# Two bias vectors folded into other operations, and GpSimd's products of the first round placed after a wait

## The chip, the cores and the metric

The kernel runs on one core of a Trainium2 chip. The metric is the device time of one execution in microseconds (us); three executions of the kernel before took 550.16, 551.51 and 554.98 us, so the median is 551.51.

## The reference, cut to what matters

The input `x` has 32 batches of 128 tokens with 128 features. A graph attention network with four rounds runs first; a transformer block (attention with 16 heads, then a mixture of eight experts) follows and is not touched here. One round of the network, as the reference has it:

```
cmd = _lin(q_base, w_qt[t], b_qt[t])
xc = x_ctx * var_drop
pl = _lin(x_loc, w_pl, b_pl)
pc = _lin(xc, w_pc, b_pc)
x_joint = concatenate([x_loc, xc, pl * pc])
q = _lin(x_joint, w_q, b_q)
k = _lin(x_joint, w_k, b_k) * _lin(cmd, w_pk, b_pk)[:, None, :]
v = _lin(x_joint, w_v, b_v) * _lin(cmd, w_pv, b_pv)[:, None, :]
for i in range(n_types):
    s = (q @ w1)[:, :, None] + (k @ w2)[:, None, :]
    edge_score = edge_score + where(adj == i, s, 0.0)
e = where(edge_score > 0, edge_score, ALPHA * edge_score)
prob = softmax(where(adj_pos, e, -9e15))
message = einsum('bij,bjd->bid', prob, v)
x_ctx = _lin(concatenate([xc, message]), w_mu, b_mu)
```

Two facts of this are used by the change. The weights `prob` of a row sum to one, so a constant added to every `v` (its bias `b_v`, times the command's factor) is the same constant added to the message. And a score is a sum of a query part and a key part, so a constant of the query part (`b_q @ w1`, one number for each of the four edge types) can as well stand in the key part.

## The kernel before, in words

All 4096 tokens stay on the chip. The work goes in groups of four batches (512 tokens), eight groups to a round, four rounds: 32 steps, numbered s = 8t + g. The first round and the last are written out; rounds two and three are a hardware loop over the round (`rounds`), with the eight groups written out inside it. In the loop an operand that belongs to a round is addressed through a register. Each engine runs its own list in the written order; semaphores tie the lists together.

A step passes through these stations. PE forms the values and the eight score columns of a group in one accumulation (`v_product`, L931, L936, L941) from the context and from `plpc`, the product of local and context projections. VectorE adds the part that comes from `x` alone (`qkx`, filled once) and splits the columns in three bf16 parts (`score_columns`, `score_parts`, L1524 to L1539), and brings the values out (`v_last_out`, `v_others_out`, L1544, L1548). GpSimd places the parts (`place`, L606, L608). PE turns them (`turn_parts`), adds the penalties that forbid the wrong edge types (`penalties`, L960) and multiplies (`score_products`, L968), which raises `t_done`. VectorE takes the maximum over the four types (`scores_out`, L1564), then row maximum, leaky slope and shift (L1569 to L1573). ScalarE takes the exponentials (`exps`, L2088), VectorE the inverse of their sum (`inverse`, L1578), ScalarE the probabilities (`probabilities`, L2097). PE turns these (`turn`, L976), ScalarE copies them (`probabilities_out`, L2073), PE forms the messages (`message`, L983), ScalarE copies each batch's message with the command's factor as a scale column (`message_out`, L2079), and PE adds messages and context (`update_context`, `update_message`, L1019). ScalarE copies the new context (`context`, L2117) and GpSimd multiplies it by the mask (`masked_context`, L641). The stations of several groups run interleaved: at step s PE turns the probabilities of group s + 1, forms the values of group s + 4 and the scores of group s + 3.

In the first round the context is the same for every token, so `plpc` is formed by GpSimd alone: a one-input operation on the mask (`first_context`, L578) and a product with the local projection (`first_locals`, L586), each over 128x512 elements; together they are `first_products`. GpSimd also adds the value bias to the values of each group (`add_bias`, L597, 128x512), and VectorE's copies of the values wait for that (`vx_ready`). The buffer `plpc` has two halves, used in turn. VectorE compares the edge types to make the penalties (`penalties_of`, L1479, eight operations of 128x2048 elements, spread over the first seven groups); `ctx_t` holds the edge types until then, so the first masked context waits for the last penalty.

The query bias comes by a matmul of its own (L902) and a copy to `qbias` (L1497); `query_key_bias` then adds it to `qkx` (L1506), adds the key bias (L1509), and for the first round the parts that come from the initial context (L1513). The key bias is a matmul of ones with `bk_w2` (L899), which VectorE forms from `ck_w2` (L1463). SP's queue holds the weights, inputs and row vectors, in the order of the code, and later the padding of the sorted rows, which waits for GpSimd's memsets of `pad_row` (L635).

Of the kernel before, what the change touches and what calls it, by code (L numbers as in the profile page):

```python
# [16 lines left out]
GB = 4  # L17
# [15 lines left out]
def _columns():  # L33
    at = 0
    for name, n in (("bias", 24), ("fside", B), ("qin", D), ("qt", T_ITER * D), ("pk", D), ("pv", D),
# [10 lines left out]
                                    "qt3", "init", "iq", "ik", "ln1g", "ln1b", "bo"))}  # L46
# [3 lines left out]
         "ln2g": (524, 652), "ln2b": (652, 780), "gate": (780, 792), "bv": (792, 920)}  # L50
NR = 920
# [61 lines left out]
def build(nc, x, xT, adj, mask, weights, rowvecs, consts, ids, w1, w2, b2, out):  # L113
# [3 lines left out]
    with ExitStack() as ctx:  # L117
        def sb(name, shape, dt=F32):
            return ctx.enter_context(nc.sbuf_tensor(name, shape, dt))

        def sem(name):
            return ctx.enter_context(nc.semaphore(name))
# [74 lines left out]
        cv = sb("cv", [128, T_ITER, B])  # L197
        bq_w1 = sb("bq_w1", [128, TYPES])
        query_fold = sb("query_fold", [128, 3, TYPES])
        qbias = sb("qbias", [128, TYPES])  # L200
# [148 lines left out]
        def fillers(t):  # L349
# [6 lines left out]
        (z_chain, cmd_ready,          ckw2_ready, bqw1_ready, setup_mm, fold_ready,          kbias_ready, qbias_ready, consts_ready, wx_ready, wv_const) = (sem(n) for n in (  # L356
             "z_chain", "cmd_ready",
             "ckw2_ready", "bqw1_ready", "setup_mm",
             "fold_ready", "kbias_ready", "qbias_ready",
# [19 lines left out]
        CMD_MM, PK_MM, PV_MM, QUERY_MM, KBIAS_MM, QBIAS_MM, FIRST_MM = 1, 2, 3, 5, 8, 9, 10  # L379
# [157 lines left out]
        def _(pool):  # L537
# [8 lines left out]

            pool.wait_ge(S("u_out"), 1)
# [40 lines left out]
            def first_products(g):  # L588
                first_context(g)
                first_locals(g)  # L590

            def add_bias(g):

                pool.wait_ge(vx_even, g + 1)
                pool.wait_ge(vx_odd, g + 1)
                bs = slice(g * GB, (g + 1) * GB)
                pool.tensor_tensor(vx[:, bs, :], vx[:, bs, :], R("bv").unsqueeze(1).broadcast_to([128, GB, D]), ALU.add)\  # L597
                    .then_inc(S("vx_ready"), 1)

# [12 lines left out]
            first_products(0)  # L612
            pool.wait_ge(in_bv, 16)
            add_bias(0)
            first_context(1)
            pool.wait_ge(S("spread_ready"), 3 + TYPES)
            place(0)
            first_locals(1)
            add_bias(1)
            pool.wait_ge(v_done, 1)  # L620
            key_columns(0, 2)
            first_products(2)
            place(1)
            add_bias(2)
            pool.wait_ge(v_done, 2)
            key_columns(0, 3)
            first_products(3)
            place(2)
            add_bias(3)
            pool.wait_ge(v_done, 3)  # L630
            key_columns(0, 4)
            place(3)
            first_products(4)
            add_bias(4)
# [8 lines left out]
            def step(t, g):  # L643
                s = t * G + g
                if ahead(t, g, 5):
                    pool.wait_ge(v_done, s + 4)
                    key_columns(*after(t, g, 5))
                if opens(s) and opens(s + 5):
                    first_products(s + 5)
                if ahead(t, g, 4):  # L650
                    place(s + 4)
                if opens(s) and opens(s + 5):
                    add_bias(s + 5)
                if not closing(t):
                    pool.wait_ge(t_done, s + 4)
                    if isinstance(s, int) and s == 0:
                        pool.wait_ge(pen_done, 2 * TYPES)
                    masked_context(s, t, g)
# [181 lines left out]
        def _(pe):  # L840
# [60 lines left out]
            pe.wait_ge(bqw1_ready, 1)  # L901
            pe.matmul(PC0[:, 0:TYPES], C("ones"), bq_w1[:, :], start=True, stop=True).then_inc(setup_mm, 1)  # L902
# [119 lines left out]
            pe.wait_ge(qbias_ready, 1)  # L1022
# [415 lines left out]
        def _(dve):  # L1438
# [24 lines left out]
            dve.tensor_scalar(bk_w2[:, :], ck_w2[:, :, :].rearrange("p a i -> p (a i)"), bias("k"), None, ALU.mult)\  # L1463
# [18 lines left out]
            def biases():  # L1482

                dve.wait_ge(setup_mm, KBIAS_MM)
                dve.tensor_copy(kbias[:, 1:T_ITER, :, :].rearrange("p t b i -> p (t b i)"),
                                PT0[:, :, :].rearrange("p a n -> p (a n)")[:, D:GT]).then_inc(kbias_ready, 1)
                dve.wait_ge(S("first_ready"), 1)
                columns_of = W("maskt", 0, B).unsqueeze(2).broadcast_to([128, B, TYPES])
                dve.tensor_tensor(key_first.rearrange("p (b i) -> p b i", i=TYPES), columns_of,
                                  key_rows.rearrange("p (b i) -> p b i", i=TYPES), ALU.mult).then_inc(S("qk_first"), 1)  # L1490
                dve.tensor_tensor(query_first.rearrange("p (b i) -> p b i", i=TYPES), columns_of,
                                  query_rows.unsqueeze(1).broadcast_to([128, B, TYPES]), ALU.mult).then_inc(S("qk_first"), 1)
                dve.wait_ge(S("qk_first"), 1)
                dve.tensor_tensor(kbias[:, 0, :, :].rearrange("p b i -> p (b i)"), PT0[:, 0, :], key_first, ALU.add)\
                    .then_inc(kbias_ready, 1)
                dve.wait_ge(setup_mm, QBIAS_MM)
                dve.tensor_copy(qbias[:, :], PC0[:, 0:TYPES]).then_inc(qbias_ready, 1)  # L1497

            def query_key_bias(ga, gb, more):

                dve.wait_ge(vx_even, gb)
                dve.wait_ge(vx_odd, gb)
                dve.wait_ge(qbias_ready, 1)
                dve.wait_ge(kbias_ready, 2)
                bs = slice(ga * GB, gb * GB)
                dve.tensor_tensor(qkx[:, bs, :, 0:TYPES], qkx[:, bs, :, 0:TYPES],  # L1506
                                  qbias[:, :].unsqueeze(1).unsqueeze(1).broadcast_to([128, (gb - ga) * GB, T_ITER, TYPES]),
                                  ALU.add).then_inc(S("qkx_ready"), 1)
                dve.tensor_tensor(qkx[:, bs, :, TYPES:QK], qkx[:, bs, :, TYPES:QK],  # L1509
                                  kbias[:, :, bs, :].rearrange("p t b i -> p b t i"), ALU.add).then_inc(S("qkx_ready"), 1)  # L1510
                dve.wait_ge(S("qk_first"), 2)
                dve.wait_ge(S("qkx_ready"), more + 1)
# [73 lines left out]
            query_key_bias(0, 2, 0)  # L1586
            dve.wait_ge(S("qkx_ready"), 3)
            columns(0, 0, 0)
            dve.wait_ge(S("vx_ready"), 1)
# [3 lines left out]
            query_key_bias(2, 4, 3)  # L1593
            penalties_of(0, 2)
            columns(1, 0, 1)
            dve.wait_ge(S("vx_ready"), 2)
            v_out(1, 1)
            penalties_of(0, 3)
            dve.wait_ge(S("qkx_ready"), 6)
            scores_out(0)  # L1600
            columns(2, 0, 2)
            dve.wait_ge(S("vx_ready"), 3)
# [5 lines left out]
            dve.wait_ge(S("vx_ready"), 4)  # L1608
            v_out(3, 3)
            query_key_bias(4, G, 6)  # L1610
            inverse(1)
            dve.wait_ge(S("qkx_ready"), 9)

            def step(t, g):
                s = t * G + g
                tn, n = after(t, g, 4)
                if ahead(t, g, 2):
                    scores_out(s + 2, (s, g) if closing(t) and conditioned(g) else None)
                if isinstance(s, int) and s == 0:
                    penalties_of(1, 1)  # L1620
                if ahead(t, g, 4):
                    columns(s + 4, tn, n)
                    if opens(s + 4):
                        dve.wait_ge(S("vx_ready"), s + 5)
# [387 lines left out]
        def _(act):  # L2012
# [121 lines left out]
            exps(1)  # L2134
            message_out(0, 0, 0)
# [189 lines left out]
def layouts(a):  # L2325
# [8 lines left out]
    for n, v in (("qin", c["b_qin"]), ("pl", c["b_pl"]), ("pc", c["b_pc"]), ("q", c["b_q"]), ("k", c["b_k"]),  # L2334
# [3 lines left out]
                 ("ln1b", f["ln1_b"])):  # L2338
# [11 lines left out]
                              f["ln2_b"], f["b_group"], f["b_expert"].reshape(-1), c["b_v"]]).reshape(1, NR)  # L2350
# [13 lines left out]
```

## Time and profile before

| | |
|---|---|
| median of the runs shown | 551.51 us |
| profiled execution, its own time | 553.61 us |
| its span, first to last instruction | 551.8 us |
| mean granted clock of PE | 0.976 of full speed |
| PE busy | 493.1 us, 89% |
| VectorE (DVE) busy | 418.1 us, 76% |
| ScalarE (ACT) busy | 382.1 us, 69% |
| GpSimd (POOL) busy | 276.6 us, 50% |

Busy shares are of the span. The rounds of the network lie between about 20 and 270 us; what follows is the transformer block. PEld is the loading of weights into PE, which overlaps its matmuls. A line number is a line of the kernel; the names behind an operation are the tensors it writes and reads, and `room_w`, `room_v` and `room_p` are large buffers cut into many parts, so that different things share these names.

### The profile page before, as it was taken

What the parts mean: (1) busy time and instruction counts of PE and PEld (TensorE: products, weight loads), DVE (VectorE), ACT (ScalarE), POOL (GpSimd) and SP (SyncE); (2) the same over time, 40 slices, a digit from 0 to 9 for tenths busy, and PEclk for the clock granted to TensorE, in tenths of its full rate; (3) what the DMA queues carried; (4) which work ended last, traced back from release to release, by engine and by line L of the source; (5) the groups of instructions that cost most, each with busy time, mean ns of one, the idle gap of its engine ahead of it and who ended that gap; (6) DMA issues with size and microseconds to landing.
All of it is one profiled execution on the core that took longest, in us unless ns stands there. A gap on an engine that the chain in (4) does not pass through costs nothing. (4 is left out here: it accounts for less than half of the span.)

```text
span 551.8 us, 15046 instructions
## 1 busy us (share of the span) xinstructions
PE 493.1 (89%) x4987; PEld 339.7 (62%) x4987; DVE 418.1 (76%) x1160; ACT 382.1 (69%) x1155; POOL 276.6 (50%) x477
## 2 busy tenths in 40 slices
PE   5998799999999999999999999999998887687870
PEld 3765467777776777765455555656565576676860
DVE  3589988888888888998655777878888776566562
ACT  3567688888888888778467686777786665475660
POOL 0495652222222222119144456878887586455443
PEclk9999999999999999999999999999999999799796
DMA  8700999999999700501400000011051154233310
GB/s 349 305 4 1 245 269 258 276 275 265 260 267 261 195 0 0 153 2 76 153 2 3 2 1 13 31 41 51 21 203 40 41 123 142 79 111 89 96 48 8
DMA packets 49957, 65.66 MB, mean 119 GB/s; under 512 B 2510, under 2 KB 45523, under 8 KB 48737
## 3 DMA queue, kind: packets, MB, share of 16 engines
q1 hardware_dynamic: 47104, 58.42, 39.2%
q0 software_dynamic: 2784, 6.37, 3.3%
q8 instruction: 38, 0.62, 0.5%
q14 instruction: 31, 0.25, 0.2%
HBM read 21.04 MB, written 44.19 MB: 118 GB/s over the span
## 5 line engine op out<-in xcount | busy, mean ns | idle before, releaser
L1668 DVE TENSOR_REDUCE nm<-SC 128x8 f32<-128x1024 f32 x64 | 75.4, 1219 | 30.5 <-PE SC L1139 29.9
L2181 ACT ACTIVATE room_p<-ST 128x512 f32<-128x512 f32 (+1 forms) x96 | 64.2, 739 | 35.9 <-PE ST L1158 35.8
L1564 DVE TENSOR_REDUCE room_w<-SC 128x512 f32<-128x2048 f32 x32 | 73.0, 2282 | 1.0 <-PE SC L968 1.0
L606 POOL TENSOR_TENSOR spread<-parts,units 128x48 bf16<-128x48 bf16 x32 | 8.8, 276 | 124.5 <-DVE parts L1539 124.5
L2088 ACT ACTIVATE room_w<-room_w,shift 128x128 f32<-128x128 f32 x128 | 49.8, 390 | 19.4 <-DVE shift L1573 19.4
L835 POOL DMA_INDIRECT out<-room_v x39 | 38.3, 982 | 37.5 <-DVE room_v L2004 25.2
L2079 ACT ACTIVATE room_w<-ST,cv 128x128 f32<-128x128 f32 x128 | 36.4, 365 | 18.4 <-PE ST L983 18.4
L983 PEld LDWEIGHTS ST<-room_w 128*128 128x128 f32 x256 | 33.1, 191 | 14.2 <-issue 13.0
L2097 ACT ACTIVATE room_w<-room_w,inv 128x128 f32<-128x128 f32 x128 | 41.0, 407 | 0.1
L719 POOL DMA_INDIRECT sorted_rows<-room_w,slot_i x32 | 33.4, 1044 | 15.1 <-issue 12.7
L936 PE MATMUL ST<-room_w 128*128 128x136 f32 x256 | 40.2, 279 | 0.0
L1152 PE MATMUL ST<-room_v,room_w 32*128 32x512 f32 x256 | 36.5, 638 | 3.2 <-DVE room_w L1657 1.5
L641 POOL TENSOR_TENSOR ctx_t<-room_w 128x512 f32<-128x512 f32 x24 | 30.5, 1270 | 14.3 <-PE SC L968 12.0
L1178 PE MATMUL SC<-room_p,room_w 128*32 128x128 f32 x1024 | 35.3, 276 | 1.5 <-issue 0.6
L727 POOL TENSOR_TENSOR room_v<-room_w,cst 128x512 f32<-128x512 f32 x28 | 28.9, 1042 | 13.2 <-PE SC L1139 11.3
L1139 PE MATMUL SC<-room_v,room_w 32*128 32x512 f32 x256 | 35.5, 617 | 0.0
L936 PEld LDWEIGHTS ST<-room_w 128*128 128x128 f32 x256 | 34.5, 190 | 1.0 <-issue 1.0
L983 PE MATMUL ST<-room_w 128*128 128x128 f32 x256 | 34.1, 276 | 0.9 <-issue 0.9
L1019 PE MATMUL ST<-room_w,w 128*128 128x512 f32 x64 | 32.8, 594 | 0.0
L1178 PEld LDWEIGHTS SC<-room_p,room_w 128*32 128x32 f32 x1024 | 26.4, 109 | 7.0 <-issue 1.7
L931 PE MATMUL ST<-room_w,ctx_t 128*128 128x136 f32 x192 | 30.1, 279 | 0.0
L2283 ACT ACTIVATE room_v<-SC 128x128 f32<-128x128 f32 x39 | 10.6, 271 | 27.2 <-PE SC L1431 14.8
(312 smaller groups left out, 1354.0 us busy)
## 6 DMA issues: line engine op xcount, KB each, us to landing
sorted_rows<-w SPq DMA_DIRECT2D x8, 4290.0 KB, 41.9
room_v<-sorted_rows SPq DMA_DIRECT2D x39, 130.0 KB
x_t<-xT SPq DMA_DIRECT2D x2, 1024.0 KB, 8.1
ctx_t<-adj SPq DMA_DIRECT2D x1, 2048.0 KB, 17.0
biased_rows<-room_w SPq DMA_DIRECT2D x2, 1024.0 KB, 4.3
room_w<-biased_rows SPq DMA_DIRECT2D x8, 256.0 KB
room_w<-mask SPq DMA_DIRECT2D x1, 1536.0 KB, 20.0
w<-weights SPq DMA_DIRECT2D x1, 1356.0 KB, 8.7
```

What stands on the lines that cost most here:

```text
L835: pool.indirect_dma_start(out, bass.IndirectOffsetOnAxis(ap=number, axis=0), fin[:, t % OUTS, :], None, bounds_check=TOK - 1, oob_is_err=F ...
L936: mm = pe.matmul(V[:, b, 0:D + QK], plpc[:, g % 2, b * N:(b + 1) * N], w_v[:, g % 2, b, 1, :], start=opens(s) and b in (0, 3), stop=not op ...
L983: mm = pe.matmul(M[:, b, :], v_s[:, g % 4, b, :], prob_t[:, b, :], start=True, stop=True)
L1139: mm = pe.matmul(SC[:, r, :], q_s[at, g % 2, b * N:(b + 1) * N], k_m[at, g % 2, :, b * N:(b + 1) * N], start=True, stop=True)
L1152: pe.matmul(ST[:, r, :], k_s[at, g % 2, b * N:(b + 1) * N], q_m[at, g % 2, :, b * N:(b + 1) * N], start=True, stop=False)
L1178: mm = pe.matmul(OT[STRIP * j:STRIP * (j + 1), half * N:(half + 1) * N], v_a[:, g % 2, b, at:at + STRIP], ex[:, v % 2, r, i * N:(i + 1) * ...
L1564: dve.tensor_reduce(logit[:, :, :], SC[:, :, :].rearrange("p b (i m) -> p b m i", i=TYPES), AX_X, ALU.max)\
L1668: dve.tensor_reduce(nm[:, v % 2, 2 * PER_R * pair:2 * PER_R * (pair + 1)], SC[:, 2 * pair:2 * pair + 2, :].rearrange("p r (i n) -> p (r i) ...
L2079: op = act.activation(msg_s[:, b * N:(b + 1) * N], M[:, b, :], ACT.Copy, scale=scale)
L2088: op = act.activation(expo[:, b, :], leaky[:, b, :], ACT.Exp, bias=shift[:, b:b + 1], accum_out=total[:, b:b + 1])
L2097: op = act.activation(prob[:, b, :], expo[:, b, :], ACT.Copy, scale=inv[:, b:b + 1])
L2181: act.activation(ex[:, v % 2, first:last, :], ST[:, first:last, :], ACT.Exp)\
```

## The change

The value bias leaves the values: GpSimd's `add_bias` goes, with the waits on `vx_ready`. GpSimd forms `bv_cv` once, the bias times the command's factor of every round and batch, and ScalarE's message copy adds it as a bias column beside its scale column, with Identity in the place of Copy. The bias itself moves from the row vectors to a column of the weights.

The query bias leaves `qkx`: its matmul, its copy and the three additions go, and VectorE's `bk_w2` takes it in, in one operation more complex than before.

GpSimd's list of the first round is written anew. The one-input operations come earlier, where the buffer half allows it. The long products (`first_locals`) of group 2 and later wait for the scores of a group (`t_done`), that is for the point at which VectorE begins the maximum over types; the ones of groups 3 and 4 wait for an inverse too, the ones of group 5 and later for the values of the group before (`v_evac`).

```
@@ set-up on GpSimd, before its wait for the query fold
+            pool.wait_ge(in_w, 16)
+            pool.wait_ge(cmd_ready, CV_OUT)
+            pool.tensor_tensor(bv_cv[:, :, :].rearrange("p t b -> p (t b)"), cv[:, :, :].rearrange("p t b -> p (t b)"),
+                               bias("bv").broadcast_to([128, T_ITER * B]), ALU.mult).then_inc(S("bvcv_ready"), 1)
@@ GpSimd, first round
-            first_products(0)
-            pool.wait_ge(in_bv, 16)
-            add_bias(0)
-            first_context(1)
+            def beside_scores(s):
+                if s > 0:
+                    pool.wait_ge(inv_done, s)
+                pool.wait_ge(t_done, s + 1)
+            first_context(0)
+            first_locals(0)
+            first_context(1)
+            first_locals(1)
             place(0)
-            first_locals(1)
-            add_bias(1)
-            pool.wait_ge(v_done, 1)
             key_columns(0, 2)
-            first_products(2)
+            first_context(2)
             place(1)
-            add_bias(2)
             key_columns(0, 3)
-            first_products(3)
+            first_context(3)
+            beside_scores(0)
+            first_locals(2)
             place(2)
-            add_bias(3)
             key_columns(0, 4)
+            first_context(4)
+            beside_scores(1)
+            first_locals(3)
             place(3)
-            first_products(4)
-            add_bias(4)
+            first_context(5)
+            beside_scores(2)
+            first_locals(4)
...
@@ GpSimd, every step
-                if opens(s) and opens(s + 5):
-                    first_products(s + 5)
                 if ahead(t, g, 4):
                     place(s + 4)
-                if opens(s) and opens(s + 5):
-                    add_bias(s + 5)
+                if opens(s) and opens(s + 6):
+                    first_context(s + 6)
+                if opens(s):
+                    pool.wait_ge(v_evac, 2 * (s + 5))
                 if not closing(t):
                     pool.wait_ge(t_done, s + 4)
+                if opens(s) and opens(s + 5):
+                    first_locals(s + 5)
+                if not closing(t):
                     masked_context(s, t, g)
@@ PE
-            pe.wait_ge(bqw1_ready, 1)
-            pe.matmul(PC0[:, 0:TYPES], C("ones"), bq_w1[:, :], start=True, stop=True).then_inc(setup_mm, 1)
...
-            pe.wait_ge(qbias_ready, 1)
@@ VectorE
-            dve.tensor_scalar(bk_w2[:, :], ck_w2[:, :, :].rearrange("p a i -> p (a i)"), bias("k"), None, ALU.mult)\
+            dve.wait_ge(bqw1_ready, 1)
+            dve.scalar_tensor_tensor(bk_w2[:, :].rearrange("p (a i) -> p a i", i=TYPES), ck_w2[:, :, :], bias("k"),
+                                     bq_w1[:, :].unsqueeze(1).broadcast_to([128, T_ITER * B, TYPES]), ALU.mult, ALU.add)\
...
-                dve.tensor_copy(qbias[:, :], PC0[:, 0:TYPES]).then_inc(qbias_ready, 1)
...
-                dve.tensor_tensor(qkx[:, bs, :, 0:TYPES], qkx[:, bs, :, 0:TYPES],
-                                  qbias[:, :].unsqueeze(1).unsqueeze(1).broadcast_to([128, (gb - ga) * GB, T_ITER, TYPES]),
-                                  ALU.add).then_inc(S("qkx_ready"), 1)
...
-            dve.wait_ge(S("vx_ready"), 1)
@@ ScalarE
-                    op = act.activation(msg_s[:, b * N:(b + 1) * N], M[:, b, :], ACT.Copy, scale=scale)
+                    added = bv_cv[:, bass.ds(t, 1), g * GB + b:g * GB + b + 1].rearrange("p t b -> p (t b)")
+                    op = act.activation(msg_s[:, b * N:(b + 1) * N], M[:, b, :], ACT.Identity, scale=scale, bias=added)
...
+            act.wait_ge(S("bvcv_ready"), 1)
             message_out(0, 0, 0)
```

## Rows read from the trace of the kernel before

**Rows 1.** Windows: bounds, us, busy of PE, PEld, DVE, ACT, POOL, clock, DMA, GB/s
```profile
60.00:80.00 20.00, 17.13 (x140) 11.67 (x138) 18.46 (x30) 13.87 (x44) 12.38 (x17) 1.00 1.09 261
...
100.00:120.00 20.00, 20.00 (x174) 13.82 (x173) 17.03 (x38) 16.33 (x57) 6.13 (x12) 1.00 1.10 276
```
**Rows 2.** Timeline, PE, rounds one to three: start us, us, operation, count, idle before
```profile
106.16 0.86 PE L931 MATMUL ST<-room_w,ctx_t 128*128 128x136 f32 x6
...
133.29 0.60 PE L976 MATMUL ST<-cst,room_w 128*128 128x128 f32 x4
133.73 0.86 PE L931 MATMUL ST<-room_w,ctx_t 128*128 128x136 f32 x6
```
**Rows 3.** Timeline, VectorE, first round
```profile
17.63 0.42 DVE L462 COPY room_v<-SC 128x256 f32<-128x256 f32 x1 [3.01 <-PE SC L865]
...
34.27 1.28 DVE L1530 CAST parts<-qk 128x32 bf16<-128x32 f32 x1
...
39.10 2.29 DVE L1564 TENSOR_REDUCE room_w<-SC 128x512 f32<-128x2048 f32 x1 [1.03 <-PE SC L968]
...
59.52 3.43 DVE L1479 TENSOR_SCALAR room_p<-ctx_t 128x2048 bf16<-128x2048 int32 x2
62.87 2.28 DVE L1564 TENSOR_REDUCE room_w<-SC 128x512 f32<-128x2048 f32 x1
...
83.11 2.29 DVE L1564 TENSOR_REDUCE room_w<-SC 128x512 f32<-128x2048 f32 x1
```
**Rows 4.** Groups by shape, VectorE, 20 to 84 us: count, busy us, mean ns, idle
```profile
L1570 DVE SCALAR_TENSOR_TENSOR room_w<-room_w 128x512 f32<-128x512 f32 x6 | 5.7, 958 | 0.0
...
L1530 DVE CAST parts<-qk 128x32 bf16<-128x32 f32 x8 | 2.9, 364 | 0.3
L1506 DVE TENSOR_TENSOR room_w<-room_w,qbias 128x128 f32<-128x128 f32 x2 | 2.7, 1339 | 0.5 <-ACT room_w L464 0.5
L1537 DVE CAST parts<-res 128x32 bf16<-128x32 f32 x8 | 2.4, 300 | 0.3
```
**Rows 5.** Timeline, GpSimd, first round
```profile
34.24 1.27 POOL L586 TENSOR_TENSOR room_w<-room_w,room_v 128x512 f32<-128x512 f32 x1
...
59.45 1.27 POOL L597 TENSOR_TENSOR room_v<-room_v,rowv 128x512 f32<-128x512 f32 x1
```
**Rows 6.** Timeline, ScalarE, in the loop
```profile
130.74 1.14 ACT L2079 ACTIVATE room_w<-ST,cv 128x128 f32<-128x128 f32 x4 [0.75 <-PE ST L983]
131.76 1.28 ACT L2097 ACTIVATE room_w<-room_w,inv 128x128 f32<-128x128 f32 x4
```
**Rows 7.** Timeline, PE's weight loads, outside the loop and in it
```profile
105.42 0.14 PEld L976 LDWEIGHTS ST<-cst,room_w 128*128 128x128 f32 x1 [0.36 <-ACT room_w L2097]
...
133.09 0.56 PEld L976 LDWEIGHTS ST<-cst,room_w 128*128 128x128 f32 x4 [0.47 <-ACT room_w L2097]
```
**Rows 8.** Groups by shape, ScalarE, 0 to 240 us
```profile
L2079 ACT ACTIVATE room_w<-ST,cv 128x128 f32<-128x128 f32 x108 | 30.7, 366 | 16.6 <-PE ST L983 16.6
...
L2073 ACT ACTIVATE room_w<-ST 128x512 f32<-128x512 f32 x28 | 16.6, 591 | 1.8 <-PE ST L976 1.8
L2117 ACT ACTIVATE room_w<-ST,w 128x512 f32<-128x512 f32 x24 | 16.5, 687 | 3.5 <-POOL ctx_t L641 3.3
...
L2020 ACT ACTIVATE ck<-ST,w 128x128 f32<-128x128 f32 x1 | 0.4, 368 | 1.4 <-PE ST L873 1.4
```
**Rows 9.** Instructions of line 2079, ScalarE's sequencer: ns min/median/max, first and last start
```profile
L2079 ACTq FUSED_REGOPS  x64: 46/46/60, 116.9 to 220.8; - x64
```
**Rows 10.** Timeline, PE, first round and last round
```profile
45.79 0.86 PE L936 MATMUL ST<-room_w 128*128 128x136 f32 x6
...
48.20 0.66 PE L976 MATMUL ST<-cst,room_w 128*128 128x128 f32 x4 [0.43 <-ACT x_t L2049]
...
71.19 0.66 PE L976 MATMUL ST<-cst,room_w 128*128 128x128 f32 x4
...
264.22 0.66 PE L976 MATMUL ST<-cst,room_w 128*128 128x128 f32 x4 [0.20 <-ACT room_w L2097]
```

More of the change, by code:

```diff
@@ L45 @@
 BIAS = {n: i for i, n in enumerate(("qin", "pl", "pc", "q", "k", "mu", "cb", "pk", "pv", "qt0", "qt1", "qt2",
-                                    "qt3", "init", "iq", "ik", "ln1g", "ln1b", "bo"))}
+                                    "qt3", "init", "iq", "ik", "ln1g", "ln1b", "bo", "bv"))}
 NW_FIRST = WCOLS["wk"][0]
 RCOLS = {"iv": (0, 128), "bo": (128, 256), "bog": (256, 268), "ln1g": (268, 396), "ln1b": (396, 524),
-         "ln2g": (524, 652), "ln2b": (652, 780), "gate": (780, 792), "bv": (792, 920)}
-NR = 920
+         "ln2g": (524, 652), "ln2b": (652, 780), "gate": (780, 792)}
+NR = 792
 HEADS = 16
@@ L197, in build @@
         cv = sb("cv", [128, T_ITER, B])
+        bv_cv = sb("bv_cv", [128, T_ITER, B])
         bq_w1 = sb("bq_w1", [128, TYPES])
         query_fold = sb("query_fold", [128, 3, TYPES])
-        qbias = sb("qbias", [128, TYPES])
         qk = sb("qk", [128, GB, QK])
@@ L355, in build @@
             "in_w", "in_w2", "in_x", "in_x2", "in_adj", "in_mask", "in_rest", "in_c", "in_bv"))
-        (z_chain, cmd_ready,          ckw2_ready, bqw1_ready, setup_mm, fold_ready,          kbias_ready, qbias_ready, consts_ready, wx_ready, wv_const) = (sem(n) for n in (
+        (z_chain, cmd_ready,          ckw2_ready, bqw1_ready, setup_mm, fold_ready,          kbias_ready, consts_ready, wx_ready, wv_const) = (sem(n) for n in (
              "z_chain", "cmd_ready",
              "ckw2_ready", "bqw1_ready", "setup_mm",
-             "fold_ready", "kbias_ready", "qbias_ready",
+             "fold_ready", "kbias_ready",
              "consts_ready", "wx_ready", "wv_const"))
@@ L377, in S @@
             return sems[name]
-        CMD_MM, PK_MM, PV_MM, QUERY_MM, KBIAS_MM, QBIAS_MM, FIRST_MM = 1, 2, 3, 5, 8, 9, 10
+        CMD_MM, PK_MM, PV_MM, QUERY_MM, KBIAS_MM, FIRST_MM = 1, 2, 3, 5, 8, 9
         FOLD_MM = (4, 6, 7)
@@ L586, in first_locals @@
                 pool.tensor_tensor(plpc[:, g % 2, :], plpc[:, g % 2, :], pl_t[:, cols], ALU.mult).then_inc(plpc_done, 1)
[L588 to L598, printed above, removed]
             def place(s):
@@ L1495, in biases, with query_key_bias @@
                     .then_inc(kbias_ready, 1)
-                dve.wait_ge(setup_mm, QBIAS_MM)
-                dve.tensor_copy(qbias[:, :], PC0[:, 0:TYPES]).then_inc(qbias_ready, 1)
-            def query_key_bias(ga, gb, more):
+            def query_key_bias(ga, gb):
                 dve.wait_ge(vx_even, gb)
                 dve.wait_ge(vx_odd, gb)
-                dve.wait_ge(qbias_ready, 1)
                 dve.wait_ge(kbias_ready, 2)
                 bs = slice(ga * GB, gb * GB)
-                dve.tensor_tensor(qkx[:, bs, :, 0:TYPES], qkx[:, bs, :, 0:TYPES],
-                                  qbias[:, :].unsqueeze(1).unsqueeze(1).broadcast_to([128, (gb - ga) * GB, T_ITER, TYPES]),
-                                  ALU.add).then_inc(S("qkx_ready"), 1)
                 dve.tensor_tensor(qkx[:, bs, :, TYPES:QK], qkx[:, bs, :, TYPES:QK],
@@ L1511, in query_key_bias @@
                 dve.wait_ge(S("qk_first"), 2)
-                dve.wait_ge(S("qkx_ready"), more + 1)
                 dve.tensor_tensor(qkx[:, bs, 0, 0:TYPES], qkx[:, bs, 0, 0:TYPES],
@@ L1585, in _ @@
             biases()
-            query_key_bias(0, 2, 0)
-            dve.wait_ge(S("qkx_ready"), 3)
+            query_key_bias(0, 2)
+            dve.wait_ge(S("qkx_ready"), 2)
             columns(0, 0, 0)
-            dve.wait_ge(S("vx_ready"), 1)
             v_out(0, 0)
@@ L1592, in _ @@
             penalties_of(0, 1)
-            query_key_bias(2, 4, 3)
+            query_key_bias(2, 4)
             penalties_of(0, 2)
             columns(1, 0, 1)
-            dve.wait_ge(S("vx_ready"), 2)
             v_out(1, 1)
             penalties_of(0, 3)
-            dve.wait_ge(S("qkx_ready"), 6)
+            dve.wait_ge(S("qkx_ready"), 4)
             scores_out(0)
             columns(2, 0, 2)
-            dve.wait_ge(S("vx_ready"), 3)
             v_out(2, 2)
@@ L1607, in _ @@
             columns(3, 0, 3)
-            dve.wait_ge(S("vx_ready"), 4)
             v_out(3, 3)
-            query_key_bias(4, G, 6)
+            query_key_bias(4, G)
             inverse(1)
-            dve.wait_ge(S("qkx_ready"), 9)
+            dve.wait_ge(S("qkx_ready"), 6)
             def step(t, g):
@@ L1622, in step @@
                     columns(s + 4, tn, n)
-                    if opens(s + 4):
-                        dve.wait_ge(S("vx_ready"), s + 5)
                     v_last_out(s + 4, n)
@@ L2337, in layouts @@
                  ("iq", f["in_proj_b"][:D]), ("ik", f["in_proj_b"][D:2 * D]), ("bo", f["out_proj_b"]), ("ln1g", f["ln1_g"]),
-                 ("ln1b", f["ln1_b"])):
+                 ("ln1b", f["ln1_b"]), ("bv", c["b_v"])):
         cols[:, BIAS[n]] = v
@@ L2349, in layouts @@
     rowvecs = np.concatenate([f["in_proj_b"][2 * D:], f["out_proj_b"], np.zeros(LOGITS, np.float32), f["ln1_g"], f["ln1_b"], f["ln2_g"],
-                              f["ln2_b"], f["b_group"], f["b_expert"].reshape(-1), c["b_v"]]).reshape(1, NR)
+                              f["ln2_b"], f["b_group"], f["b_expert"].reshape(-1)]).reshape(1, NR)
     return {"xT": np.ascontiguousarray(a["x"].transpose(2, 0, 1).reshape(128, TOK)),
```

## The prediction

> **What bounds the kernel now.** I read the windows first: in the middle of the rounds PE is busy 20.00 us of 20 at a granted clock of 1.00 (2.4 GHz), in the first round 17.13 of 20 while VectorE has 18.46 [rows 1]. So the first round (to about 83 us) hangs on VectorE and its partners, the later steps on PE, at 6.89 us each (the value product at 106.16 and the one of four steps later at 133.73 [rows 2]). What a change is worth is read in each stretch by itself.
>
> In the first round VectorE's timeline and groups show instructions far longer than their kind: the query bias addition of 128 elements 1.34 us, the two casts of 32 on average 0.36 and 0.30 where a lone one takes 0.18, one of them 1.28 [rows 3, 4]. GpSimd's row beside that cast says why: its product starts at 34.24 and runs 1.27, and the cast ends just behind it [rows 5]. The two engines hold each other up; the score reduction, which reads PSUM, stays near 2.29 beside GpSimd's work. Over the round I count some 7 us of such holding on VectorE, besides 3.1 us in the three additions that the change removes. But VectorE also waits: 1.03 us for PE ahead of the first reduction [rows 3].
>
> In the steady stretch the timelines show how thin the cover is. Message copies start at 130.74 on ScalarE, the four probabilities behind them end at 131.76 + 1.28 = 133.04 [rows 6], PE's weight load for the turn follows at 133.09 [rows 7], the turn at 133.29, the value product at 133.73 [rows 2], the next message copies a step later, at 130.74 + 6.89 = 137.63. That loop passes through ScalarE once a step.
>
> **The change, part by part.**
>
> *Query bias.* Removed: two matmuls (0.14 us of pitch), VectorE's copy (0.15), three additions (twice 1.34 [rows 4], and 0.41). Added: bk_w2 takes two tensors, 0.49 before and perhaps 0.7, near 11.8 us; VectorE then stands idle 3.01 before 17.63 [rows 3], which hides it. Without that cover it costs 0.2.
>
> *Value bias, GpSimd's side.* Eight additions of 1.27 (longer when held) go. One 128x128 product comes at about 11.5, in GpSimd's wait for the query fold, long before ScalarE needs it; without that cover some 0.4. VectorE's waits on vx_ready ended no idle time. The row vectors' transfer gets 64 KB smaller and nobody waits for it. The padding's memsets, hence the transfers that SP's queue holds for them, come some 1.5 us earlier; they run where PE is full [rows 1], so nothing.
>
> *Value bias, ScalarE's side.* 128 message copies turn from Copy with a per-partition scale into Identity with scale and bias: two columns read instead of one. No row has two. The price of one is in the rows: a 128x512 copy without any takes 591 ns, one with a bias column 687, so 96; and at 128 elements a scale column in Copy (366) and a bias column in Identity (368) come to the same [rows 8]. It is in the pitch too, since four message copies advance 1.02 us [rows 6], 0.255 each, always 0.11 less than one takes. Bounds for the second column: 0 (fetched along with the first) and 0.09 by these rows, with another 0.046 in the loop, where each copy has one register operation today [rows 9]. I take 0.09, as both kinds show the same price alone: 0.36 us a step. The Trainium skill, "ScalarE: Activation LUTs", section "What ACT_TABLE_LOAD costs", says that each such pointer operand adds about 93 ns; by it the four copies of a step would cost 0.37 more and the sum below would come out the same, whereas a single fetch for both would give 549.8. The rows agree with the rule for one operand (96 ns); none shows it for two.
>
> What the 0.36 does: a turn released by ScalarE has its value product 0.50 behind the load, 0.44 as here plus the 0.06 that the turn released at 71.19 takes longer (0.66 [rows 10] against 0.60 [rows 2]). In the loop that is 133.59 where PE came by itself at 133.73: slack 0.14. The chain is 2.30 on ScalarE + 0.05 + 0.50 + 3.90 from the value product to the next copies = 6.75; plus 0.36 it is 7.11, over PE's 6.89 by 0.22. In the unrolled steps the load comes at 105.42 [rows 7] and the value product at 106.16 [rows 2]: slack 0.24, over by 0.12. From 83 to 235 us there are 22 such steps, and 64 register operations at four copies a step [rows 9] put 16 of them in the loop: 16 x 0.22 + 6 x 0.12 = **+4.2 us**. In the last steps ScalarE's probabilities release a turn for which PE waits (264.22 [rows 10]) and a last message copy follows: 0.3 + 0.36 = **+0.7**.
>
> *GpSimd's order, first round.* This is a walk; each figure is an estimate from the durations in the rows.
> - Until the first reduction VectorE saves 1.2 at its addition and later the 1.1 of the cast, but the score columns wait for PE, which is only 0.15 earlier, and PE's own products for the local terms end near 37.6. So the first reduction starts at 38.5 against 39.10 [rows 3]: -0.6.
> - The products of groups 2 to 5 now wait for the scores; on GpSimd the placing and the key columns are queued behind, and PE's value product, then VectorE's columns, wait for them. Group 3's product waits for the second scores and the inverse, about 45.5, and ends at 46.8. PE's value product, at 45.79 before, starts 1.05 later, the turn at 48.20 [rows 10] 0.6 later; ScalarE's exponentials hang on it and VectorE's reciprocal on these, so the third reduction comes only 0.1 earlier.
> - From there to 62.87 VectorE never rests. Its casts lose 1.3 of holding (the other 1.1 was counted above). At the two penalties of 59.52 [rows 3] GpSimd's addition of 59.45 [rows 5] is gone, but group 6's one-input operation (0.77) and group 5's product come just there: the fourth scores are done by 58, so the wait for them holds nothing back. One hold of 0.6 and one of 1.1 replace one of 1.0. The fourth reduction comes at 62.4, -0.4, and the masked context behind it likewise.
> - Up to the seventh reduction two holds go that the scaled maximum shows (six take 958 ns on average, alone 680 [rows 4]: 1.7), while ScalarE's copies put 0.36 a step into the chain that then decides. 82.2 against 83.11 [rows 3]: **-0.9** (without the second column -1.7). Bounds: -2.9, if VectorE wins at the penalties and group 3's product costs nothing; +0.7, if only that delay reaches the path.
>
> Sum: -0.9 + 4.2 + 0.7 = +4.0. The profiled execution took 553.6 us (span 551.8), so 557.6 on its basis; the median of the runs shown is 551.5, 2.1 lower, and 551.5 + 4.0 = **555.5**.
>
> **Rivals.**
> 1. *The second column is free, so it gets faster.* Both columns are read together, PE stays the bound, the first round gives 1.7: 549.8. For it: no row has two columns, and ScalarE idles 0.75 before its message copies [rows 6]. Against: that idle time lies ahead of PE's message and cannot be drawn on, and each column alone has its price. It decides below 0.035 us per copy (a slack of 0.14 over four).
> 2. *The loop's register work, slower.* In the loop the bias column needs an offset of its own; a second 46 ns operation in every copy's pitch gives 0.54 a step, 7.29 against 6.89: 16 x 0.40 + 0.7 - 0.9 + 0.7 = +6.9, 558.4. For it: one such operation per copy today [rows 9]. Against: these copies follow each other closer than they are long, so that one is hidden.
> 3. *GpSimd's wait takes back the first round.* The value product of group 3 comes late and the products meet the penalties as the additions did; the round ends 0.7 later: 557.1. Against: the two holds at the scaled maximum surely go.
> 4. *The holding was dearer than I reckon.* The round gives 2.9, the copies cost as above: 553.5.
>
> **How the numbers follow.** Forecast 0.53, rival 1 0.20, rival 2 0.12, rival 3 0.09, rival 4 0.06. The predicted time is the forecast's 555.5. Its own range is 553.3 to 557.8: the round between -2.9 and +0.7, and the better part of a microsecond between runs. The whole range goes down to rival 1 and stops short of rival 2: 549.3 to 557.8, leaving out a third of rival 1, most of rival 2 and little else, 0.2 in all. One per cent, about what a measurement of this kernel can tell, is 5.5 us, so slower begins at 557.0: most of rival 2 (0.10), half of rival 3 (0.05), 0.06 of the forecast: 0.21. Faster than 546.0 takes rival 1 with far more gained in the first round: 0.02. Within 1%: 0.77.
>
> **What would show it.** Message copies of 0.45 us with a pitch of 0.345, turns released by ScalarE at every step, PE idle in the windows from 100 to 220, steps of 7.1 us: forecast. Copies of 0.37 and steps of 6.89: rival 1. Steps near 7.3 and copies further apart than they are long, in the loop alone: rival 2. The seventh reduction later than 83.1: rival 3; before 81: rival 4. Products beside the reductions at groups 2 to 4 but among the penalties at group 5, and casts back at 0.18, show the walk right. I am wrong in kind if steps lengthen while the copies do not.

## The result, and the profile after

The changed kernel takes **560.10 us** (median of 10 runs, 559.02 to 562.09) against 552.70 us for the kernel before (10 runs, 549.55 to 555.70): a ratio of 1.0139, 95% interval 1.0109 to 1.0168. The forecast was 555.5 us with a range up to 557.8, so the kernel is slower, as forecast, but by 7.4 us and not by 4. Four further executions of the changed kernel are on record that are not among the ten: 555.11, 559.21, 560.41 and, in a slower state of the chip, 565.02. The profiled execution took 560.41 us, span 558.5; before it was 551.8.

The middle rounds look much as forecast. Windows of the changed kernel (bounds, us, busy of PE, PEld, DVE, ACT, POOL, clock, DMA share, GB/s), to be held against [rows 1]:

```profile
60.00:80.00 20.00, 18.46 (x142) 12.61 (x143) 15.34 (x32) 16.79 (x54) 11.55 (x15) 1.00 1.09 274
100.00:120.00 20.00, 19.97 (x169) 12.98 (x168) 16.97 (x37) 16.87 (x56) 6.13 (x12) 1.00 1.10 280
```

PE does 169 matmuls in 20 us where it did 174. The page's group of the message copies (count, busy, mean ns, idle before), and then ScalarE's, the weight loads' and PE's timeline in the loop, against [rows 2, 6, 7, 8]:

```profile
L2068 ACT ACTIVATE room_w<-ST,bv_cv,cv 128x128 f32<-128x128 f32 x128 | 48.1, 455 | 23.8 <-PE ST L983 23.7
...
130.74 1.51 ACT L2068 ACTIVATE room_w<-ST,bv_cv,cv 128x128 f32<-128x128 f32 x4 [1.01 <-PE ST L983]
132.13 1.28 ACT L2086 ACTIVATE room_w<-room_w,inv 128x128 f32<-128x128 f32 x4
...
133.46 0.42 PEld L976 LDWEIGHTS ST<-cst,room_w 128*128 128x128 f32 x4 [0.85 <-ACT room_w L2086]
...
133.95 0.86 PE L931 MATMUL ST<-room_w,ctx_t 128*128 128x136 f32 x6
...
141.09 0.86 PE L931 MATMUL ST<-room_w,ctx_t 128*128 128x136 f32 x6
```

A copy with two columns takes 455 ns, with one 366. The four copies end 0.37 us later, the load of the turn waits 0.85 us for ScalarE where it waited 0.47, and from one value product to the next it is 7.14 us (133.95 to 141.09) where it was 6.89.

In the first round VectorE's timeline reads, against [rows 3]:

```profile
38.41 2.29 DVE L1558 TENSOR_REDUCE room_w<-SC 128x512 f32<-128x2048 f32 x1 [1.60 <-PE SC L968]
...
58.46 2.35 DVE L1480 TENSOR_SCALAR room_p<-ctx_t 128x2048 bf16<-128x2048 int32 x2
60.73 2.28 DVE L1558 TENSOR_REDUCE room_w<-SC 128x512 f32<-128x2048 f32 x1
...
81.96 2.29 DVE L1558 TENSOR_REDUCE room_w<-SC 128x512 f32<-128x2048 f32 x1
```

Up to here the sum comes out: the seventh reduction comes 1.15 us earlier than before, the last of the 32 at 259.34 where it was 255.36, that is 3.98 later, and the forecast's sum was 4.0. What it lacks lies behind the rounds, in the transformer block, which the change does not touch. Here are GpSimd and VectorE there before:

```profile
339.30 0.19 POOL L702 COPY room_w<-id_s 128x1 int32<-128x1 int32 x1 [0.72 <-PE ST L1158]
340.36 1.25 POOL L719 DMA_INDIRECT sorted_rows<-room_w,slot_i  x1 [0.87 <-issue]
...
340.22 2.36 DVE L1668 TENSOR_REDUCE nm<-SC 128x8 f32<-128x1024 f32 x2 [1.15 <-PE SC L1139]
345.51 2.36 DVE L1668 TENSOR_REDUCE nm<-SC 128x8 f32<-128x1024 f32 x2
```

and after the change:

```profile
343.63 0.19 POOL L704 COPY room_w<-id_s 128x1 int32<-128x1 int32 x1 [0.72 <-PE ST L1157]
346.94 1.25 POOL L721 DMA_INDIRECT sorted_rows<-room_w,slot_i  x1 [3.12 <-issue]
348.56 1.05 POOL L689 TENSOR_TENSOR rstd<-ve,cst 128x4 f32<-128x4 f32 x1
...
344.55 2.35 DVE L1656 TENSOR_REDUCE nm<-SC 128x8 f32<-128x1024 f32 x2 [1.15 <-PE SC L1138]
349.65 1.01 DVE L1724 SCALAR_TENSOR_TENSOR shift<-mv,rstd 128x4 f32<-128x4 f32 x1 [1.22 <-POOL rstd L689]
352.04 2.35 DVE L1656 TENSOR_REDUCE nm<-SC 128x8 f32<-128x1024 f32 x2
```

Ahead of one scatter of the sorted rows GpSimd stands still for 3.12 us, with nothing to wait for that the profile shows ("issue"); before it was 0.87. The standard deviation `rstd` behind the scatter is late, VectorE waits 1.22 us for it, and the two row-top reductions stand 7.49 us apart (344.55 to 352.04) instead of 5.29. The other pairs of the block keep their distances within 0.4 us (the largest difference, 0.36, is at the first pair, and every profile with two columns has it).

What happens in these 3 us is in the DMA view of the changed kernel, 343.8 to 346.9 (GB/s in 40 slices of 0.078 us, then the queues):

```profile
GB/s 0 0 0 0 0 0 0 0 0 0 0 0 106 0 0 0 0 0 0 0 0 0 0 0 0 0 0 0 0 0 0 0 0 0 0 0 0 0 211 0
...
q8 instruction: 1, 0.02, 2.9%
q14 instruction: 1, 0.01, 1.1%
```

Two transfers of instructions, of 8 KB (106 GB/s for 0.078 us) near 344.8 and of 16 KB near 346.8, the second just ahead of the scatter. In the kernel before, two transfers of these sizes stand between 333 and 335, the larger one first (40 slices of 0.05 us):

```profile
GB/s 0 0 0 0 0 0 0 0 0 0 0 0 328 0 0 0 0 164 0 0 0 0 0 0 0 0 0 0 0 0 0 0 0 0 0 0 0 0 0 0
...
q8 instruction: 1, 0.02, 4.0%
q14 instruction: 1, 0.01, 1.5%
```

There GpSimd waits 1.78 us for PE anyway (333.11 to 334.89). Of the two sizes only the 8 KB goes with the stall. Transfers of 16 KB come every 6 to 13 us throughout the block, and the one near 346.8 has not moved: it lies 2.3 us behind the row top of 344.55, and in the kernel before, where nothing stalls, one lies 2.5 us behind the row top of 340.22 (342.6 to 344.2, slices of 0.04 us):

```profile
GB/s 0 0 0 410 0 0 0 0 0 0 0 0 0 0 0 0 0 0 0 0 0 0 0 0 0 0 0 0 0 0 0 0 0 0 0 0 0 0 0 0
...
q8 instruction: 1, 0.02, 3.8%
```

The 8 KB transfer, by a count of the instructions in the traces, lies before the change and after it in the pause ahead of the 384th instruction that GpSimd executes. What moved is the code. GpSimd executes 781 instructions where it executed 792, waits included, since eight additions and some waits went and one product came. All 11 lie ahead of this point, and the scatter is the 386th where it was the 397th. That made the theory for the experiments: **the code of GpSimd is fetched in pieces, and a list that is 11 instructions shorter moves the scatter to the edge of a piece, which lay in a wait before.** The rival was that something in the changed rounds arrives late.

### The profile page after: what moved, and what is told of

Read it like the earlier page. It is cut to its first block and busy times, and to the rows that moved or that the text cites. A ratio compares the mean times of both kernels' runs of the same rounds, so it can differ in the third digit from the quotient of the medians.

```text
span 558.5 us, 15022 instructions
## 1 busy us (share of the span) xinstructions
PE 494.6 (89%) x4985; PEld 334.1 (60%) x4985; DVE 411.2 (74%) x1156; ACT 391.9 (70%) x1155; POOL 266.4 (48%) x470
## 5 line engine op out<-in xcount | busy, mean ns | idle before, releaser
L2068 ACT ACTIVATE room_w<-ST,bv_cv,cv 128x128 f32<-128x128 f32 x128 | 48.1, 455 | 23.8 <-PE ST L983 23.7
```

## The experiments

Kernels of one group below shared their runs of the kernel before: 550.96 us (7 runs) for the first four, 551.51 (28 runs) for the next three, 551.63 (18 runs) for the last two.

**One column.** The changed kernel with the old copy; the added bias is left out.

```
-                    op = act.activation(..., ACT.Identity, scale=scale, bias=added)
+                    op = act.activation(..., ACT.Copy, scale=scale)
```

> The changed kernel with the message copy back at Copy and its scale column alone; the added bias is left out of the computation, everything else of the change stays. Theory (the second column's 0.09 us per copy lengthens the loop message copy, probabilities, turn, value product): copies back at 0.37, steps back at 6.89 us, PE busy 20.00 of 20 from 100 to 220 us; the rounds then end about 1.5 us earlier than in the kernel before, and the whole is 5.4 us or more shorter than the changed kernel: 551 to 555. Rival (the order of GpSimd's list or the changed code after the rounds cost most of the 7.4): steps may go back to 6.89, but the time stays at 557 or more.

Measured: 555.20 us, ratio 1.0098 (1.0077 to 1.0118). From the seventh to the last reduction it is 172.69 us, before 172.25, after the change 177.38: the second column costs 4.7. But the kernel is still 4 us slower than before by the medians (5 by the ratio), although in its profile the last reduction comes 0.73 earlier (254.63). The stall is there at the scatter:

```profile
341.84 1.25 POOL L721 DMA_INDIRECT sorted_rows<-room_w,slot_i  x1 [3.06 <-issue]
```

This profile is of the fastest of the five executions (551.47 us), and its span of 549.7 is even shorter than the 551.8 before. What follows the block's last row top takes 112.7 to 118.3 us in the eleven profiles, 113.4 here and 118.2 before. So spans of single profiles can't be held against each other, but the stretches up to the last row top can; in those this kernel is 2.7 us behind the kernel before.

**Two columns in the kernel before.** The same edit the other way, with `cmd` as the added column (so another value is added).

```
-                    op = act.activation(..., ACT.Copy, scale=scale)
+                    added = cmd[:, bass.ds(t, 1), g * GB + b:g * GB + b + 1]...
+                    op = act.activation(..., ACT.Identity, scale=scale, bias=added)
```

> The kernel before with one edit: the message copy becomes Identity with its scale column and a bias column taken from the commands (cmd) in the place of the value bias, so the messages are wrong by that column. Theory: steps of 7.01 us outside the loop and 7.15 in it, the rounds 5.2 us longer, total +5 to +6 against the kernel before, and the first round keeps its long casts and penalties. Rival (the column is not what costs): less than +2.

Measured: 557.31 us, ratio 1.0115 (1.0087 to 1.0142). Seventh to last reduction 177.05, that is 4.8 more than before; the row tops stand 5.29 apart (345.97 to 351.26). The column is priced alike in both kernels, and the stall does not come with it.

**A column that needs no register in the loop.** The changed kernel with the bias column of round one in all rounds.

```
-                    added = bv_cv[:, bass.ds(t, 1), g * GB + b:g * GB + b + 1]...
+                    added = bv_cv[:, 0, g * GB + b:g * GB + b + 1]
```

> The changed kernel with the bias column always taken from round one, so that its address needs no register in the loop; the messages of rounds two to four get the bias of round one. Theory (the register work is hidden, or nearly): steps in the loop 7.10 to 7.15, the total within 1 us of the changed kernel. Rival 2 of the prediction (a second register operation sits in every copy's pitch): steps in the loop fall to 7.0 and the total by 3 us.

Measured: 559.75 us, ratio 1.0148 (1.0113 to 1.0184). Seventh to last reduction 176.95, 0.43 less than with the register. So a register operation per copy is all but hidden (steps of 7.11 in the loop against 7.14), and rival 2 falls.

**The changed kernel again**, for a second profile.

> The changed kernel itself, unchanged, for a second trace. Theory (GpSimd's wait of 3.1 us before a scatter of the transformer block, 2.2 us more than in the kernel before, is a late fetch of its code, at the same place in every execution as the code's length is fixed): the wait is there again before the same scatter, and the total is 7 us over the kernel before. Rival (it was chance in one execution): no such wait, or another place, and the span is 2 us shorter than 558.5.

Measured: 560.81 us, ratio 1.0190 (1.0155 to 1.0225). The stall stands there again (3.05), and steps and block as in the first profile. The first round does not: its seventh reduction comes at 83.71, where the first profile had 81.96, and its last at 261.08, 5.72 later than before and not 3.98. PE's timeline in the first round says why, here in this run and then in the first profile of the same kernel:

```profile
47.04 1.69 PE L936 MATMUL ST<-room_w 128*128 128x136 f32 x6 [1.70 <-POOL room_w L590]
```

```profile
46.96 0.93 PE L936 MATMUL ST<-room_w 128*128 128x136 f32 x6 [1.70 <-POOL room_w L590]
```

The same six matmuls, after the same wait of 1.70 us for group 3's product, take 1.69 us in the one and 0.93 in the other. The granted clock of the windows 44 to 47 and 47 to 51 is 1.00 and 0.57 in this run:

```profile
44.00:47.00 3.00, 1.34 (x7) 0.51 (x7) 3.00 (x3) 2.54 (x7) 2.89 (x2) 1.00 0.00 0
47.00:51.00 4.00, 3.96 (x20) 3.93 (x20) 1.83 (x5) 0.56 (x1) 0.00 (x0) 0.57 0.00 0
```

In the second window PE runs for the most part at 1.2 GHz, which costs 1.7 us; in the first profile it stayed at 2.4 GHz, with PE busy 1.30 us of the three ahead. Before the change PE was busy 2.41 us of these three, and its clock was full there in each profile of a kernel with the old first round.

**Padding.** Now the theory on the stall. Tiny memsets at the head of GpSimd's list, where it waits until 11.6 us anyway, move all later code and nothing else. Eleven of them put the block's scatters back to the place in the list that they had before the change.

```
+            for i in range(11):
+                pool.memset(filler[:, i : i + 1], 0.0)
             pool.memset(spread[:, :, :, :], 0.0).then_inc(S("spread_ready"), 1)
```

> The changed kernel with 11 tiny memsets of [128,1], each about 0.05 us, put at the head of GpSimd's list, where GpSimd then waits until 11.6 us anyway. The only other thing that they do is to put every later instruction of GpSimd back to about the place in its list that it had before the change. Theory (a fetch of GpSimd's code falls on the instruction ahead of the scatter of the row tops, because the change made the list 11 instructions shorter): the 3.12 us idle time ahead of that scatter goes, the two row-top reductions around it stand 5.3 us apart again and not 7.4, the time is 2.2 us below the changed kernel's, about 558. Rival (the wait comes from something else in the changed rounds, a transfer or a slot that is late): the interval stays at 7.4 us and the time at 560.

Measured: 556.21 us (12 runs), ratio 1.0073 (1.0051 to 1.0095), 0.66% below the changed kernel's first ratio, or 3.6 us, give or take 2.0 by the two intervals (below the second, 1.0190, by more). GpSimd's timeline has the scatter back at

```profile
344.94 1.25 POOL L724 DMA_INDIRECT sorted_rows<-room_w,slot_i  x1 [0.87 <-issue]
```

and the row tops stand 5.30 apart (344.79 to 350.09). The 8 KB transfer now falls at 338.42, where GpSimd waits 1.78 us for PE; by the count it is ahead of the 384th instruction again.

**The kernel before, shifted** by 117 memsets: 117 + 11 = 128, so that the scatters come exactly 128 instructions behind their place in the changed kernel.

```
+            for i in range(117):
+                pool.memset(filler[:, i : i + 1], 0.0)
```

> The kernel before with 117 tiny memsets of [128,1] at the head of GpSimd's list, some 6 us in a wait of 13 us. If the code is fetched in pieces of 128 instructions (8 KB), this puts the later instructions where the changed kernel has them, 11 back. Theory: the row-top interval that is 5.3 us in the kernel before becomes 7.4, and the time rises by about 2.2 us, to 554 to 555, with nothing of the change in it. If the pieces have another size, the stall may fall elsewhere or nowhere and the time stays within 1 us of before. Rival (the stall comes from the changed rounds): no such interval and no change of time.

Measured: 555.11 us (11 runs), ratio 1.0071 (1.0040 to 1.0103). Not one operation of the change is in this kernel, and it has the stall at the same scatter, 3.18 us, with the row tops 7.55 apart (340.35 to 347.90). The pause with the 8 KB transfer is ahead of its 512th instruction, 128 behind the 384th. It has a second loss behind it. PE waits 2.16 us for VectorE's row tops there, and the clock falls; windows of this kernel around it:

```profile
342.80 1.25 POOL L722 DMA_INDIRECT sorted_rows<-room_w,slot_i  x1 [3.18 <-issue]
...
346.50:350.50 4.00, 1.84 (x39) 1.42 (x39) 3.79 (x12) 1.84 (x6) 3.34 (x9) 1.00 0.09 33
350.50:353.50 3.00, 2.79 (x32) 1.50 (x33) 1.96 (x11) 0.71 (x3) 1.88 (x5) 0.56 0.00 0
```

The next row tops come 7.06 us later, where it is 5.48 without the stall: 1.6 more. The profiles with one column and with the static column have this second loss as well (1.3 and 1.2), the two of the changed kernel do not. So by the traces a stall takes 2.2 us by itself and up to 3.8 with the second loss. The runs agree with that, 3.6 by the padding and 3.9 by this kernel (0.0071 x 551.5, interval 2.2 to 5.7), but their intervals are too wide to say how often the second loss comes.

**One column, padded**: both edits on the changed kernel, the added bias left out.

> The changed kernel with message copies of one column (Copy with scale, as before; the added value bias is left out of the result) and with the 11 memsets at the head of GpSimd's list. Theory: neither the second column's 4.9 us nor the fetch stalls of the block (2.1 and 1.3 in the same kernel without the memsets) are left, so only the first round's gain of 0.7 to 1.2 us stands: 549.5 to 550.5 where the kernel before has 551. Rival (stall from the changed rounds): 554 to 555, as without the memsets.

Measured: 551.55 us (12 runs), ratio 0.9995 (0.9972 to 1.0017). Column and stall together account for the whole slowdown, within the 1.2 us or so of the interval. The gain of the first round, though, does not show in the median: in this profile PE runs at a low clock (0.59 from 47 to 51) from its value product at 46.99 on, as in the changed kernel's second one, and the seventh reduction comes at 82.93.

**The old order, one column**: GpSimd's products of the first round go back to where they were; the additions stay out, and 14 memsets make up for the shorter list.

```
-            beside_scores(0)
-            first_locals(2)
...
+            first_context(2)
+            first_locals(2)
+            place(1)
```

> As the padded kernel with message copies of one column (the added value bias is left out of the result), and GpSimd's products of the first round go back to where they stood before the change: no wait for the maximum over types, the placing and the key columns behind them; 14 small memsets keep the block's scatters where they stood. So only the removed additions (value bias on GpSimd, query bias on VectorE) differ from the kernel before. Theory (the waiting product of group 3 made PE come 1.17 us late at 46.96, and in some executions PE then runs at half clock until about 50.5, another 1.7): PE's value product comes before 46, PE runs at full clock there, the third reduction starts near 50.7 and no longer at 51.75 or 53.4; what the wait gained at the later reductions (the fourth came 2.1 earlier) goes in part. Sum: seventh reduction between 81.0 and 82.5, time 549 to 551 where the kernel before has 551.5. Rival (the waiting order is what gave the first round its gain): third reduction near 51.7, fourth back at 62 to 63, seventh at 83, time 551 to 552.

Measured: 552.01 us (12 runs), ratio 1.0006 (0.9986 to 1.0027): the same within the intervals. My theory was that without the wait for group 3's product PE would come before 46 at full clock. The run does not bear it out: PE's value product comes at 46.58, hardly earlier, and the clock falls all the same (0.63 from 47 to 51). But another wait took the place of the first, so it does not refute it either. What keeps PE now is the placing, GpSimd's timeline:

```profile
43.92 1.40 POOL L603 COPY spread<-parts 128x48 bf16<-128x48 bf16 x1
```

This copy takes 0.40 in the kernel before, where it starts 0.2 us ahead of VectorE's comparison of the edge types (44.13 and 44.35). Here it starts behind it (43.92 and 43.76) and takes 1.40; PE waits 2.12 us for it, and the value product is 0.8 later than before the change. The placing starts 0.5 us after VectorE's last part, where it was 0.15; why is not shown.

**The old order, two columns, padded.**

> The changed kernel with its message copies of two columns, with GpSimd's products where they stood before the change (no wait for the maximum over types) and 14 small memsets that keep the block's scatters where they stood. Theory: the second column costs its 4.9 us as before, the fetch stalls are gone, the first round as in the run with one column and the old order plus 0.7; so 553.5 to 556 against 556.2 for the padded kernel with the waiting order. Rival (the waiting order is what gave the first round its gain): 556.5 to 557.5.

Measured: 557.27 us (7 runs), ratio 1.0095 (1.0060 to 1.0130), against 1.0073 (1.0051 to 1.0095) with the waiting order. The intervals overlap, so which order is better is not settled. In its profile the placing is held as above, and the clock stays full.

## Why the prediction was right in the rounds and short by what lies behind them

- **What failed is the last step of the sum: it had no term for the transformer block, and no reason for leaving it out.** "Sum: -0.9 + 4.2 + 0.7 = +4.0" ends with the rounds. A removed instruction was costed on its engine's time and on the waits around it, never on where it puts the code behind it. The shorter list of GpSimd costs 2.2 us of stall and, in three of the five profiles with the stall, another 1.2 to 1.6 through PE's clock; 3.6, give or take 2.0, by the padded kernel. 560.1 less 3.6 is 556.5, within the range. Another 1.2 us of the distance to 555.5 is the kernel before itself: 552.70 in the ten runs beside the changed kernel, 551.51 in the three that the forecast was added to.
- **The message copy held.** Forecast 0.45 us with a step of 7.11 in the loop and 7.01 outside; measured 0.455, 7.14 and 7.01. The rounds from the seventh reduction on cost 5.1 us (forecast 4.2 + 0.7) in the changed kernel, 4.8 in the kernel before with a second column. One sign failed: PE was to stand idle from 100 to 220, but it shows 119.2 us busy of 120 (120.0 before), so the longer steps hardly show as idle time. The Trainium skill, "ScalarE: Activation LUTs", section "What ACT_TABLE_LOAD costs", gives about 93 ns for each pointer operand; the trace agrees for two of them, with 89 ns from the first to the second.
- **Rival 1** (the second column is free) fell by the 455 ns, **rival 2** (the register) by the run with a static column, 0.02 us a step.
- **The first round** came out at -1.15 in the first profile (forecast -0.9), and its steps only partly as walked. The first reduction at 38.41 and the third unchanged were right; the fourth was not. The prediction had two holds at the penalties and -0.4. VectorE held its own there (two comparisons in 2.35 us, unheld; GpSimd's operation beside them took 2.86), and it came 2.1 earlier. The masked context behind it starts only 0.6 earlier (62.48 for 63.08), and by the seventh reduction half of the gain is gone. That the round's end came out near the forecast is luck: the fourth reduction was 1.7 earlier than forecast, and 1.4 of that was lost again by the seventh. What the walk did not have at all is PE's clock: the wait of 1.70 us behind group 3's product was foreseen as a delay of 1.05 (measured 1.17), but in three of the eight profiles with a changed first round the clock fell behind it or behind the placing, and the third reduction came 1.2 to 1.7 later than before. So rival 3's sign, a seventh reduction later than 83.1, is there in one profile (83.71), by way of the clock, which rival 3 did not have either. In the three one-column kernels the round's gain at the seventh reduction is 0.2 to 1.2 us, and their last reductions come between 0.7 earlier and 0.3 later than before.
- **Rival 4**'s gain was there at the fourth reduction (-2.1) and down to -1.15 at the seventh, where it had -2.9.

By terms, in the first profile: -1.15 to the seventh reduction, +5.13 from there to the last, +2.61 across the block's row tops (2.20 of it at the stall, 0.36 at the first pair, with the second column), +0.11 to the end; 6.70, the difference of the spans.

Nothing here points to a version worth more than noise: with neither column nor stall the time is that of the kernel before.

## What to carry to other kernels

Removing instructions moves the code behind them. When a stretch that a change does not touch gets slower, look there for an engine that idles on "issue" beside a transfer of an instruction queue, and move the edge with a few dummy instructions in an early wait; it took some 3.6 us back here, about half of a slowdown. And count operand columns of small ScalarE copies before moving a bias there: 89 ns on 128 copies cost 5 us, while the eight GpSimd additions that they replaced lay almost wholly under other work. A new wait of some 2 us ahead of PE has two prices, the wait and, in some executions, a lower clock behind it.

## What was not expected of the hardware

- GpSimd stands still for 3.05 to 3.18 us when it meets such an edge outside a wait; five profiles show it. It moves with the number of instructions ahead of it, at a period that divides 128 instructions (8 KB, if the transfer of 8 KB holds them), and in all eleven profiles an 8 KB transfer lies in the pause at this place. The Trainium skill, "Runtime: NRT & Kernel Launch", section "Instruction fetch mechanics", says that an engine fetches its next page while it executes the current one, at 16 KiB a block, and that the cost of an edge is mostly hidden. Here the transfer is of 8 KB and begins 1.0 us after GpSimd's last copy ahead of the edge has ended (343.82 to 344.80). The edge was hidden where the engine waited for something else and cost 2.2 us where it did not. That the stall is this fetch is read from the transfer and from the place; why it comes late at this edge and not at others, and which engine the 16 KB transfers serve, stays open.
- PE's granted clock fell to about half after waits of 1.7 to 2.2 us, in some executions and not in others of the same kernel. It cost 1.2 to 1.7 us each time.
- Which of two operations on GpSimd and VectorE is held changes with small shifts: beside such a comparison on VectorE a GpSimd copy of 128x48 elements took 1.40 us where it takes 0.40.
